# Output weights centred on the chip, a shared variance for two norms, and a reordered state-space stage and soft entry

### What is the reference?

```python
def _layernorm(x, axis=-1, eps=1e-05):
    m = jnp.mean(x, axis=axis, keepdims=True)
    v = jnp.var(x, axis=axis, keepdims=True)
    return (x - m) / jnp.sqrt(v + eps)

x = _layernorm(x + L0_attn(x))            # n0: 4 recurrent layers, then a norm with weight lnf
x = _layernorm(x + L0_xattn(x, ctx) @ wo) # n1: 16 heads of 8
x = _layernorm(x + L0_ffn(x))             # n2: soft mixture
x = _layernorm(x + L1_attn(x))            # n3: convolution, state space, mlp
x = _layernorm(x + L1_xattn(x, ctx))      # n4: out @ Wp + bp
x = _layernorm(x + L1_ffn(x))             # n5: top 2 of 8 experts

# L0_ffn
xn = rms_norm(x, gamma_x)
logits = jnp.einsum('bsd,etd->bset', xn, rms_norm(slot_embeds, gamma_slot))
slots = jnp.einsum('bsd,bset->betd', xn, softmax(logits, axis=1))
processed = gelu(slots @ w1) @ w2
out = jnp.einsum('bnd,bsn->bsd', processed, softmax(logits over slots))

# L1_attn
x = x + conv4(_ln(x, ln1_w, ln1_b)) + conv_b      # causal, one filter a feature
residual = x
xp, z = split(_ln(x, lns_w, lns_b) @ in_w + in_b)
u = silu(xp) @ xp_w + xp_b                        # 16 states
h[t] = exp(-exp(A_log)) * h[t-1] + u[t]
ys = (h @ D * sigmoid(z)) @ out_w + out_b
x = residual + y                                  # y is read with sequence and token exchanged
return x + gelu(_ln(x, ln2_w, ln2_b) @ mlp_w1 + mlp_b1) @ mlp_w2 + mlp_b2
```

### What does the change do?

- The last weights of the first attention, the soft mixture, the state space, the mlp, the second attention and the experts are multiplied by the centring matrix on the chip, and so are their biases. What is added to a centred x is then centred, and n1 to n5 and ln2 have no centring product: they square x itself. The raw weights of the first pass are loaded again for the second half.
- n2 and the ln1 behind it come from one variance, by Ln with two scales and biases.
- The soft mixture's entry runs n1 and the rms norm in pairs of chunks and group 0's products ahead of the other groups.
- The convolution starts from a biased copy made on ScalarE; the state space works on the four chunks side by side in partitions, with one bias add and one scan.

```diff
-EVENTS = [chunked("load") + staggered_channels() + chunked("rwkv", "n0", "attn0", "n1", "ffn", "n2", "conv"),
+CONV = [(n, g) for two in ((0, 1), (2, 3)) for n in ("n2", "conv") for g in two]
+EVENTS = [chunked("load") + staggered_channels() + chunked("rwkv", "n0", "attn0", "n1", "ffn") + CONV,
           chunked("ssm", "mlp", "n3", "attn1", "n4", "moe", "n5")]
 
-NORMS = [staggered(True) + chunked("lnf", "n0", "n1", "rms", "n2", "ln1", "lns"), chunked("ln2", "n3", "n4", "n5")]
-CENTERED = [[n for n in names if n[0] != "rms"] for names in NORMS]
+ENTRY = [(n, g) for two in ((0, 1), (2, 3)) for n in ("n1", "rms") for g in two]
+LEAVE = [(n, g) for two in ((0, 1), (2, 3)) for n in ("n2", "ln1") for g in two]
+NORMS = [staggered(True) + chunked("lnf", "n0") + ENTRY + LEAVE + chunked("lns"), chunked("ln2", "n3", "n4", "n5")]
+VARIANCES = [[n for n in names if n[0] != "ln1"] for names in NORMS]
+CENTERED = [staggered(True) + chunked("lnf", "n0", "lns")]
...
+        def square_x_scalar(act, i, before, chunks):
+            for g in chunks:
+                act.wait_ge(x_ready, ev(i, before, g))
+                nc.scalar.activation(flat("sq", g), x_(g), ACT.Square).then_inc(squared, 1)
...
-        def outer_norm_vector(dve, i, name, keep=False):
-            for g in range(G):
+        def outer_norm_vector(dve, i, name, chunks=EVERY):
+            for g in chunks:
                 dve.wait_ge(rstd_done, nm(i, name, g))
-                if keep:
-                    nc.vector.tensor_tensor(xin_(g), A(g), flat("rs", g), ALU.mult)
-                nc.vector.tensor_tensor(x_(g), A(g), flat("rs", g), ALU.mult).then_inc(x_ready, 1)
+                nc.vector.tensor_tensor(x_(g), A(g) if name == "n0" else x_(g), flat("rs", g), ALU.mult).then_inc(x_ready, 1)
...
+        def center_weights(bank, name, blocks):
+            for b in range(blocks):
+                m = nc.tensor.matmul(bank[:, P * b:P * b + P], W(name)[:, P * b:P * b + P], W("center"),
+                                     start=True, stop=True)
+            return m
...
+            if s == SLOTS_RWKV - 1:
+                pe.wait_ge(wts_loaded, i * 16 + 16)
+                pe.wait_ge(x_ready, ev(i, f"cm{cl}", 1))
+                center_weights(B(0), "x0_o", 1)
+                center_weights(B(0)[:, P:], "s_out", 1)
+                nc.tensor.matmul(B(0)[:, 2 * P:2 * P + 1], W("center"), W("out_b"), start=True, stop=True).then_inc(w_product, 1)
+                center_weights(B(1), "f_w2", SLOTS // P).then_inc(w_product, 1)
...
+            if s == SLOTS_RWKV - 1:
+                act.wait_ge(w_product, weights_at(i, LAYERS))
+                nc.scalar.activation(wts[:, RAW_AT:RAW_AT + 2 * P], B(0)[:, 0:2 * P], ACT.Copy)
+                nc.scalar.activation(c_bias[:, 0:1], B(0)[:, 2 * P:2 * P + 1], ACT.Copy).then_inc(w_centered, 1)
+                act.wait_ge(w_product, weights_at(i, LAYERS + 1))
+                nc.scalar.activation(W("f_w2"), B(1), ACT.Copy).then_inc(w_centered, 1)
...
-                    nc.vector.scalar_tensor_tensor(x_(g), A(g), out_bias[:, :], x_(g), ALU.add, ALU.add).then_inc(x_ready, 1)
+                    nc.vector.scalar_tensor_tensor(x_(g), A(g), c_bias[:, 1:2], x_(g), ALU.add, ALU.add).then_inc(x_ready, 1)
...
-            pe.wait_ge(normed, inn(i, "rms", G - 1))
-
+            variance_tensor(pe, i, "n1", (0, 1))
+            mean_square_tensor(pe, i, (0, 1))
+            variance_tensor(pe, i, "n1", (2, 3))
             for n in range(SC):
                 columns(n)
+            mean_square_tensor(pe, i, (2, 3))
             rows(0)
             rows(1)
-            columns(SC)
             turn_dispatch(0)
             turn_combine(0)
...
-            for n in range(SC):
-                columns(n)
+            square_x_scalar(act, i, "attn0", (0, 1))
+            rstd_scalar(act, i, "n1", (0, 1))
+            mean_square_scalar(act, i, (0, 1))
+            square_x_scalar(act, i, "attn0", (2, 3))
+            rms_scalar(act, i, (0, 1))
+            rstd_scalar(act, i, "n1", (2, 3))
+            mean_square_scalar(act, i, (2, 3))
+            columns(0)
+            columns(1)
+            rms_scalar(act, i, (2, 3))
+            columns(2)
+            columns(3)
             softmaxes(0)
+            copy_turned(0)
             softmaxes(1)
-            columns(SC)
-            copy_turned(0)
...
+            outer_norm_vector(dve, i, "n1", chunks=(0, 1))
+            clamp_vector(dve, i, (0, 1))
+            rms_vector(dve, i, 0)
             split(0)
+            outer_norm_vector(dve, i, "n1", chunks=(2, 3))
+            shift(0)
+            shift(1)
+            scale(0)
+            shift(2)
+            clamp_vector(dve, i, (2, 3))
+            scale(1)
+            shift(3)
+            row_max(0)
+            scale(2)
+            split_up(0)
+            scale(3)
+            copy_turned(0)
+            row_max(1)
+            invert(0)
+            rms_vector(dve, i, 1)
             split(1)
-            for n in range(SC):
-                shift(n)
-                if n >= 1:
-                    scale(n - 1)
-            scale(SC - 1)
-            row_max(0)
-            split_up(0)
-            invert(0)
-            row_max(1)
+            split_up(1)
             shift(SC)
-            split_up(1)
-            copy_turned(0)
-            scale(SC)
...
+                if p == 0:
+                    rms_vector(dve, i, 2)
+                    rms_vector(dve, i, 3)
+                    scale(SC)
...
-            norm_tensor(pe, i, "ln1", "n2")
+            variance_tensor(pe, i, "n2", EVERY)
...
-            for g in range(G):
-                pe.wait_ge(silu_done, one(i, g))
-                nc.tensor.matmul(A(g)[0:STATE, :], W("s_xp"), flat("m0", g), start=True, stop=True).then_inc(s_u, 1)
-            for g in range(G):
-                pe.wait_ge(z_done, one(i, g))
-                pe.wait_ge(s_scanned, one(i, g))
-                nc.tensor.matmul(B(g), W("s_D")[0:STATE, :], seqs("nu", g)[0:STATE], start=True, stop=True).then_inc(s_y, 1)
+            pe.wait_ge(silu_done, one(i, G - 1))
+            for g in range(G):
+                m = nc.tensor.matmul(A(0)[32 * g:32 * g + 32, :], W("s_xp"), flat("m0", g), start=True, stop=True,
+                                     tile_position=(0, 32 * g))
+            m.then_inc(s_u, 1)
+            pe.wait_ge(z_done, one(i, G - 1))
+            pe.wait_ge(s_scanned, i + 1)
+            for g in range(G):
+                m = nc.tensor.matmul(B(g), W("s_D")[32 * g:32 * g + 32, :], seqs("nu", 0)[32 * g:32 * g + 32],
+                                     start=True, stop=True, tile_position=(32 * g, 0))
+            m.then_inc(s_y, 1)
...
-            norm_scalar(act, i, "ln1")
-            norm_scalar(act, i, "lns")
+            square_x_scalar(act, i, "ffn", EVERY)
+            for pair in HALF:
+                for g in pair:
+                    act.wait_ge(var_done, vr(i, "n2", g))
+                    nc.scalar.activation(flat("rs", g), B(g), ACT.Ln, bias=W("eps")).then_inc(ln_logged, 1)
+                for g in pair:
+                    nc.scalar.activation(flat("e1", g), B(g), ACT.Ln, bias=W("eps_eps"), scale=1.0 + EPS).then_inc(ln_logged, 1)
+                for name, to in (("n2", "rs"), ("ln1", "e1")):
+                    for g in pair:
+                        act.wait_ge(ln_logged, nm(i, name, g))
+                        nc.scalar.activation(flat(to, g), flat(to, g), ACT.Exp, scale=-0.5).then_inc(rstd_done, 1)
+            for g in range(G):
+                act.wait_ge(x_ready, ev(i, "n2", g))
+                nc.scalar.activation(flat("m0", g), xin_(g), ACT.Identity, bias=W("conv_b")).then_inc(conv_base, 1)
+            for pair in HALF:
+                square_scalar(act, i, "lns", pair)
+                for g in pair:
+                    nc.scalar.activation(x_(g), A(g), ACT.Copy).then_inc(res_centered, 1)
+                rstd_scalar(act, i, "lns", pair)
...
-                norm_vector(dve, i, "ln1", W("ln1_w"), two)
+                for g in two:
+                    dve.wait_ge(rstd_done, nm(i, "n2", g))
+                    nc.vector.tensor_tensor(xin_(g), x_(g), flat("rs", g), ALU.mult).then_inc(x_ready, 1)
+                for g in two:
+                    dve.wait_ge(rstd_done, nm(i, "ln1", g))
+                    nc.vector.scalar_tensor_tensor(seqs("hp", g), by_seq(x_(g)), W("ln1_w"), by_seq(flat("e1", g)),
+                                                   ALU.mult, ALU.mult).then_inc(normed, 1)
                 shift_vector(dve, i, "ln1", two)
-                for back in range(4):
+                for back in (3, 2, 1, 0):
                     for g in two:
-                        if back:
-                            dve.wait_ge(conv_step, conv_at(back - 1, g))
-                            n = SEQ - back
-                            acc = by_seq(flat("m0", g))[:, :, back:SEQ]
```

(110 more changed lines are left out.)

121 lines of the change are left out of this document (63 added, 58 removed).

### What does the profiler show before the change?

One profiled execution on the slowest core, in us unless ns is written; L12 is line 12 of the kernel. 1 busy time (PEld: TensorE's weight loads), 2 busy tenths in 40 slices (PEclk: granted clock), 3 DMA queues, 4 the chain that ended last, 5 costly groups with the idle time before them and its releaser, 6 DMA issues.

```text
span 1880.2 us, 26276 instructions
## 1 busy us (share of the span) xinstructions
PE 1599.4 (85%) x9080; PEld 751.0 (40%) x9080; DVE 1242.0 (66%) x1959; ACT 1134.8 (60%) x2002; POOL 162.0 (9%) x116
## 2 busy tenths in 40 slices
PE   3899898797799997589989789699998789788978
PEld 1333333264454542233333236344553236433543
DVE  7899994585555426699999468545543659434943
ACT  4777775365577764477777536467776347434743
POOL 0000000371000000000000057000000002000200
PEclk8999998899899998899999889989999899999999
DMA  4000000000000002000000000000000000100000
GB/s 158 1 19 1 19 1 0 1 2 1 1 1 1 1 19 108 1 1 19 19 0 1 1 1 3 1 1 1 1 1 23 23 23 2 46 24 1 2 1 23
DMA packets 7766, 25.82 MB, mean 14 GB/s; under 512 B 848, under 2 KB 1104, under 8 KB 6992
## 3 DMA queue, kind: packets, MB, share of 16 engines
q1 hardware_dynamic: 7632, 24.07, 3.5%
HBM read 18.83 MB, written 4.19 MB: 12 GB/s over the span
## 4 chain that ended last, share of the span: by engine, by line
PE 57%; DVE 16%; issue 13%; ACT 9%; POOL 3%; DMA 0%; DVEq 0%; ACTq 0%; POOLq 0%; SPq 0%
PE banks_lower L410 7%; PE banks_upper L1110 7%; PE banks_upper L295 5%; PE banks_upper L410 4%; PE banks_upper L965 3%; PE banks_lower L290 3%; ACT b_rs L305 2%; DVE b_m L545 2%; PE banks_upper L766 2%; PE banks_lower L753 2%; ACT b_rs L308 2%; PE banks_lower L1126 2%; PE banks_upper L967 2%; PE banks_lower L1479 2%; PE banks_lower L1487 2%
## 5 line engine op out<-in xcount | busy, mean ns | idle before, releaser
L410 PE MATMUL banks_lower<-b_m,layer_weights 128*128 128x512 f32 x512 | 259.5, 637 | 79.3 <-DVE b_m L545 61.4
L1187 ACT ACTIVATE b_vs<-banks_upper 128x512 f32<-128x512 f32 x256 | 139.5, 600 | 106.6 <-PE banks_upper L967 106.3
L410 PEld LDWEIGHTS banks_lower<-b_m,layer_weights 128*128 128x128 f32 x512 | 96.1, 196 | 222.3 <-DVE b_m L545 98.6
L300 ACT ACTIVATE b_sq<-banks_lower 128x512 f32<-128x512 f32 x144 | 83.2, 594 | 167.5 <-PE banks_lower L290 150.1
L295 PE MATMUL banks_upper<-b_sq,wts 128*128 128x512 f32 x288 | 148.2, 638 | 12.9 <-ACT b_sq L300 12.8
L290 PE MATMUL banks_lower<-x,wts 128*128 128x512 f32 x224 | 118.4, 655 | 38.2 <-DVE x L1405 14.1
L1110 PE MATMUL banks_upper<-b_vs,b_m 128*64 128x512 f32 x512 | 138.6, 617 | 0.5
L305 ACT ACTIVATE b_rs<-banks_upper,wts 128x512 f32<-128x512 f32 x144 | 97.9, 691 | 41.6 <-PE banks_upper L295 41.4
L545 DVE SCALAR_TENSOR_TENSOR b_m<-b_sq,layer_weights,b_hp 128x512 f32<-128x512 f32 x160 | 110.0, 745 | 0.0
L863 POOL TENSOR_TENSOR b_m<-b_m,b_sq 128x512 f32<-128x512 f32 x8 | 9.9, 1278 | 1016.8 <-DVE b_sq L898 1016.8
L295 PEld LDWEIGHTS banks_upper<-b_sq,wts 128*128 128x128 f32 x288 | 49.7, 199 | 110.1 <-ACT b_sq L300 96.4
(11 more groups left out here) (296 smaller groups left out, 3516.0 us busy)
## 6 DMA issues: line engine op xcount, KB each, us to landing
layer_weights<-layer_w SPq DMA_DIRECT2D x8, 836.5 KB, 5.8
context<-ctxT SPq DMA_DIRECT2D x4, 1024.0 KB, 9.7
wts<-w SPq DMA_DIRECT2D x1, 2300.0 KB, 14.0
x_in<-xT SPq DMA_DIRECT2D x8, 256.0 KB, 6.5
outT<-x SPq DMA_DIRECT2D x8, 256.0 KB, 2.0
kept<-x_in SPq DMA_DIRECT2D x4, 256.0 KB, 2.0
residual<-x SPq DMA_DIRECT2D x4, 256.0 KB, 2.3
b_kp<-x SPq DMA_DIRECT2D x4, 256.0 KB, 2.8
```

What stands on the lines that cost most here:

```text
L300: nc.scalar.activation(flat("sq", g), A(g), ACT.Square).then_inc(squared, 1)
L410: return nc.tensor.matmul(out, lwt[l % 2][:, LW[name]:LW[name] + P], rhs, start=start, stop=stop)
L1187: nc.scalar.activation(h_(n), banks[4 + n % 3][:, :], ACT.Gelu).then_inc(gelu_done, 1)
```

### How long did it take before?

| what | before |
|---|---|
| median of 3 runs | 1887.22 us |
| the profiled execution's own time | 1882.02 us |
| its span | 1880.2 us |
| PE busy | 1599.4 us (85%) |
| DVE busy | 1242.0 us (66%) |
| ACT busy | 1134.8 us (60%) |
| POOL busy | 162.0 us (9%) |
| mean granted TensorE clock | 0.942 of full speed |

### What was predicted before the run?

The prediction took the kernel, where the change acts, to be bound by serial chains with short steps on three engines, not by TensorE. Its terms, 24 + 10 + 20 - 5 = 49 us, led to 1839 us, range 1822 to 1858.

### Did it help?

Faster: a run takes 2.8% less time than it did.

The kernel takes 1832.70 us, the median of 4 runs (1829.25 to 1836.34), against 1885.15 us before (the median with a fourth run of the kernel before added to the three above): a ratio of 0.9716, 95% interval 0.9681 to 0.9752, so 2.8% faster. The profiled execution took 1829.25 us, its span is 1827.4 us.

A forecast was written before the change was run, and what follows sets the result against it.

The forecast's parts named there:

- Entry of the soft mixture: Soft stage entry: norms pipelined in chunk pairs, group 0 ahead, turned copies directly behind the last scale; 12 us a half, 24 in all.
- 8 us up to the first logit product: Soft stage entry: pairing the two norms and running group 0 ahead saves about 8 of the 20 us before the logits.
- 4 behind it: Soft stage entry: turned copies directly behind the last scale gain 4 us a half, as some displaced work returns in the first pair.
- 10 us to fall away: Soft stage entry: 10 us of row maxima, second-group shifts and splits no longer stand between last scale and turned copies.
- The rival named in the forecast: First soft pairs' deferred VectorE work stalls TensorE, ScalarE copies lengthen chains, gains vanish: 1898 us; slower by over 0.5%: 0.02.
- State space: State-space stage, one chain up to the output norm's apply: 5 us a half after some loss, 10 in all.
- The 3 us for the norms ahead of it: State-space stage: shared variance drops a norm of about 8 us, but added ScalarE work and copies give most back; net 3.
- The packing: State-space stage: four scans of 4.62 us become one of about 1.2, four bias adds one; 3 us more with the waits.
- Second pass: Four norms a half lose the centring product, squares taken as each chunk arrives: about 10 us a half, 20 in all.
- 1.5 and 3 us a half: Second pass, ln2 and n3: gains of 1.5 and 3 us from losing the centring product.
- about 6 us a half: Second pass, n4 and n5: gains of 2 and 4 us from losing the centring product.
- Added work: Centring of weights in the last recurrent slot and between the passes costs 3 to 5 us together.

### Why was the prediction right on the whole and missed in three of its terms?

The forecast was 1839 us, 48 below the kernel before, from a sum of 24 + 10 + 20 - 5. Measured are 1832.70 us; the spans differ by 52.8 us. The direction and the kind of reason (serial chains with short steps on three engines, not TensorE's throughput) were right. That the total came so near is in part luck: two terms were too high by 9.7 and 7.6 us, one was less than half of the truth, and 4.2 us came from stretches that no term was for.

- **The main cause.** By the stretches of the two traces, 15.4 us come from the state-space stage with four chunks side by side, 14.3 from the reordered entry of the soft mixture, 12.4 from the second pass, 6.6 from the norms n2, ln1 and lns between the mixture and the state space, and 4.2 from stretches up to the first attention's output product. Two runs confirm the first two: with the state-space core put back to chunks one by one the kernel took 1852.06 us, 19 more, and with the mixture's entry in its old order 1849.44 us, 17 more. Both put back a little more than the change had brought, as the granted clock there fell below that of the kernel before (0.53 against 0.72, 0.74 against 0.81). The removed centring products, which name the change, bring less: with products kept but unread in four norms of the second pass the kernel took 1842.26 us, 9.6 more; the traces put 7.7 into the second pass.
- **Entry of the soft mixture, 12 us a half forecast, 7.2 measured.** The forecast was 8 us up to the first logit product and 4 behind it, after work that returns in the first pair. Up to the logits it was 7.8. Behind them the stretch to the first expert product shrank only from 23.2 to 18.0 us, and 5.8 came back in the first pair: there the deferred norms and scaling stand on VectorE ahead of the scaling of the pair's sum, for which TensorE idles 2.11 us, and a logit product for the second group stands ahead of the next steps on TensorE, which idles 1.53 us for its operand. The forecast took 10 us to fall away between the last scaling and the first expert product. It was 7.3, as 2.6 of the old 10.6 are the turned copies themselves, and the stretch from the first logit product to that scaling grew by 2.1. So the net of the second part is a loss of 0.6, not a gain of 4; this is the step that failed. The rival named in the forecast, a stall of TensorE in the first pairs by deferred work, is real, but it is 5.8 us a half and not all of the gain. Moving that work one pair later took 2.2 us off the first pair and put 6.0 on the others.
- **State space, 5 us a half forecast, 11.0 measured.** The 3 us for the norms ahead of it came out near: 3.3. The packing was put at 3 less some loss, from scans and bias adds alone; it is 6.0 us to the output product and 1.7 behind it. What was left out are the eight products around the scan, and the clock. The four input products took 3.6 us one after another and take 1.07 us side by side, at a granted clock of 1.00 in both; the four output products took 5.8 us at 0.72 and take 1.14 us at 1.00. The 1.7 us behind are the products with the output weights: the same work took 5.47 us at 0.67 and takes 3.70 us at 1.00. With the single scan kept but the products forced in turn, the stretch took 22.4 us instead of 14.0, more than the 20.0 before, so the single add and scan alone do not carry the gain. How the 6.0 us divide between them and the products is not shown, as that run also adds waits between the products. The Trainium skill's page "TensorEngine Tiling (Array Packing)", section "Theoretical Speedup", gives up to 4 times where a dimension is at most 32; the traces have 3.61 us with the chunks one by one against 1.07 for the input products, 3.4 times, so they agree.
- **Second pass, 20 us forecast, 12.4 measured.** The forecast had 1.5 and 3 us a half for the dropped centring products of ln2 and n3, and did not reckon with TensorE's clock. From the x of the mlp to the second attention the granted clock was 1.00 and 0.91 before and 0.87 and 0.78 after, a mix of the levels 1.2 and 2.4 GHz. In ln2 of the first half the variance products of the second chunk pair took 1.98 us before and take 3.60. With the centring products issued again and unread, the clock was 0.95 and 0.91 and the stretch took 35.75 and 37.05 us instead of 35.5 and 37.2, so the removal of these two norms' products was worth next to nothing. The Trainium skill's page "TensorE: Matmul & The Clock Gate", section "Why this matters for your kernels", warns of idle gaps between bursts of products; the trace agrees, as the clock fell from 1.00 to 0.87 where the wait ahead of these products had grown from 0.58 to 2.33 us. From attention's output product on, where n4 and n5 lie, the clock was 0.92 to 0.93 before and 0.90 after, and the forecast of about 6 us a half came near: 4.4 and 5.5. Of all 12.4 us, 7.7 go when the unread products return. The other 4.7 stay, 2.8 of them in the second half's ln2, n3 and attention. In that kernel, as in the changed one, the squares do not wait for a centring product, which may be their cause; this was not tried apart.
- **Added work, 3 to 5 us forecast.** In the last recurrent slot the outer norm's start moved by 0.4 us (336.50 to 336.90). The 14 products of weights between the passes take 1.73 us and hide behind VectorE's copies of y and x.
- **What nobody forecast.** 4.2 us lie in the stretches up to the output product of the first attention, 1.8 in the first half and 2.3 in the second. In the first half the norm n0, with the same instructions, took 10.9 us at a granted clock of 0.72 before and 7.9 us at 1.00 after. Its clock is 1.00 in every kernel here that has the change. The change adds centring products of weights just ahead, in the last recurrent slot; that they raise the clock was not tried. In the second half the stretch took between 426.4 and 428.7 us in the variants that do not touch it, against 425.8 here and 428.1 before, so no part of the change is shown to cause that difference.

What stays open: how the 3.3 us of the exit norms divide between the shared variance, the dropped products and ScalarE's biased copy, which VectorE waits for (3.21 us idle at 694.67 us), was not tried; nor was the rest of the first pair's 5.8 us behind the 2.2.

### What carries over to other kernels?

Where a stage works on 16 partitions, place the chunks side by side in partitions so that products around it run together in the array, and count those products and not only the scan. Price removed TensorE work in a chain bound by latency from what stands beside it: where the clock falls with it, as in ln2 and n3 here (0.95 to 0.87), a removed product may be worth nothing. Work put off to get a pipeline started early has to land behind the step that frees a bank, or it is paid in full; pushed one pair later as a block it cost more here, 6.0 us where 2.2 were won.

### What did the runs show of the hardware?

Centring products of 128x512 float32 that nothing read cost next to no time in ln2 and n3 of the second pass, where the granted clock was 0.95 and 0.91 with them and 0.87 and 0.78 without. They cost 1.7 us up to the last gate product behind n4 and 2.5 us in n5, where the clock was 0.92 to 0.93 with them and 0.90 without. Four products of 128x512 inputs with 32 output columns each ended within 1.07 us, and four on 32 rows each within 1.14, all at a granted clock of 1.00. With a semaphore wait between them the same four took 4.36 us at 1.00 and 6.13 us at 0.73. The same four products of 128x512 with the state space's output weights took 3.70 us at a granted clock of 1.00 and 5.47 us at 0.67.
